# Five weights of two chained cross-attention layers, each loaded by one transfer of 1 MB instead of two of 512 KB

### Which function is being tuned?

```python
# layer 0: 16 heads of 32, B=4, 2048 queries and 154 keys of width 512, float32
Q = rmsnorm(x, g_q) @ Wq;  K = rmsnorm(ctx, g_c) @ Wk;  V = rmsnorm(ctx, g_c) @ Wv
attn = softmax(where(mask, Q K^T * 32**-0.5, -inf))
x = rmsnorm(x + (attn @ V) @ Wo, g_out)
# layer 1: 8 heads of 16, no norm of its inputs
X = x + (softmax(x W_q (ctx W_k)^T / 4) @ (ctx W_v)) @ W_o
out = relu(X @ w1.T + b1) @ w2.T + b2 + X
```

### What was edited?

Wk, Wv, Wo, W1 and W2 are each loaded by one transfer that covers all four chunks, at the place in the queue where the first of the two halves stood. One semaphore now counts for all four chunks. Wq keeps its two halves.

```diff
-        weight_in = {n: [sem(f"{n}_half{half}_in") for half in range(2)] for n in WEIGHTS}
+        weight_in = {n: [sem(f"{n}_in")] * 2 for n in WEIGHTS}
+        weight_in["wq"] = [sem(f"wq_half{half}_in") for half in range(2)]
...
+            def load_whole(n):
+
+                sp.dma_start(stage[n], BIG[n][0].rearrange("p (c n) -> p c n", n=D)).then_inc(weight_in[n][0], 16)
...
-            for n in range(2):
-                load_weight("wk", n)
-            load_weight("wv", 1)
+            load_whole("wk")
+            load_whole("wv")
             load_small("small_q")
-            load_weight("wv", 0)
-            load_weight("w1", 0)
+            load_whole("w1")
             load_x(1, 0)
             load_small("small_v")
             load_x(1, 1)
             spread_blocks0()
             load_small("small_k")
-            load_weight("w2", 0)
+            load_whole("w2")
             load_small("small_o")
             for n in range(3):
                 stack0(0, n)
-            load_weight("wo", 0)
-            load_weight("w2", 1)
-            load_weight("wo", 1)
+            load_whole("wo")
             for n in range(3):
                 spread_keys0(n)
-            load_weight("w1", 1)
             spread_keys1(0)
```

### What did one profiled run look like?

How to read it: one execution, slowest core, us unless ns; L and a number is a source line. 1 busy time by engine, 2 the same in 40 slices (tenths; PEclk the granted TensorE clock), 3 DMA queues, 4 the chain that set the end, 5 groups by cost and what they waited for, 6 DMA issues and landing times.

```text
span 219.9 us, 3421 instructions; the slowest of 8 cores (217.0 to 219.9 us)
## 1 busy us (share of the span) xinstructions
PE 200.0 (91%) x1282; PEld 91.2 (41%) x1282; DVE 155.0 (70%) x292; ACT 102.7 (47%) x179; POOL 60.6 (28%) x69
## 2 busy tenths in 40 slices
PE   5959999989787999769989999999999899999994
PEld 5954756975332222133332222334543322434441
DVE  6729686597799977994537679979868735686222
ACT  2666445901386644332875355655443455144400
POOL 3453224863013220152350002603660000054000
PEclk9985999999999999999999999999999999999999
DMA  5999905899921000750000100000001002002022
GB/s 126 172 310 290 292 25 84 179 207 285 179 70 32 9 0 3 171 118 1 3 0 24 48 3 1 0 3 0 0 13 54 7 3 88 7 1 98 0 95 95
DMA packets 12245, 17.04 MB, mean 77 GB/s; under 512 B 4116, under 2 KB 8516, under 8 KB 12228
## 3 DMA queue, kind: packets, MB, share of 16 engines
q1 hardware_dynamic: 12228, 16.81, 30.8%
HBM read 9.78 MB, written 2.10 MB: 54 GB/s over the span
## 4 chain that ended last, share of the span: by engine, by line
PE 64%; DVE 10%; DMA 10%; SPq 4%; ACT 3%; issue 3%; POOL 3%; ACTq 0%; DVEq 0%; POOLq 0%
PE bank L1293 36%; DMA AO<-wo 5%; DMA XF<-xt 4%; PE bank L1449 4%; PE bank L1455 4%; PE bank L1470 3%; SPq L354 3%; PE bank L1438 3%; PE bank L1411 2%; PE bank L1513 2%; PE bank L1547 2%; PE bank L1553 2%; DVE mx L993 2%; PE bank L1530 2%; POOL ry L496 1%
## 5 line engine op out<-in xcount | busy, mean ns | idle before, releaser
L993 DVE TENSOR_REDUCE mx<-bank 128x2 f32<-128x308 f32 x64 | 28.0, 472 | 8.9 <-PE bank L1411 8.5
L1293 PE MATMUL bank<-AT,WQ 128*128 128x512 f16 x108 | 28.3, 402 | 2.0 <-DVE sq L978 2.0
L638 ACT ACTIVATE Pr<-bank 128x512 f32<-128x512 f32 x32 | 18.0, 595 | 15.9 <-PE bank L1438 15.9
L1293 PE MATMUL bank<-AO,WO 128*128 128x512 f16 x96 | 22.4, 379 | 2.1 <-POOL AO L492 1.9
L1293 PE MATMUL bank<-HS,W 128*128 128x512 f16 x96 | 22.4, 379 | 0.0
L492 POOL TENSOR_TENSOR AO<-Ou,AO 128x512 f16<-128x512 f32 x8 | 9.6, 1209 | 40.2 <-ACT AO L658 40.2
L488 POOL TENSOR_TENSOR Qs<-sq,Qs 128x512 f16<-128x512 f32 x8 | 10.2, 1286 | 32.6 <-ACT Qs L628 32.6
L1411 PE MATMUL bank<-Kblk,Qs 128*128 128x308 f16 x64 | 16.2, 298 | 2.3 <-DVE mx L993 1.2
L1315 PE MATMUL bank<-ident 128*128 128x128 f32 x100 | 15.3, 312 | 2.5 <-POOL quad L454 2.5
L500 POOL TENSOR_TENSOR XF<-XF,vectors 128x512 f32<-128x512 f32 x8 | 8.7, 1111 | 31.9 <-DVE AT L1090 31.9
L1293 PEld LDWEIGHTS bank<-AT,WQ 128*128 128x128 f16 x108 | 11.0, 104 | 14.2 <-DVE sq L978 2.9
(11 more groups left out here) (177 smaller groups left out, 350.3 us busy)
## 6 DMA issues: line engine op xcount, KB each, us to landing
Qst<-Qs SPq DMA_DIRECT2D x24, 128.0 KB, 3.9
XF<-xt SPq DMA_DIRECT2D x4, 512.0 KB, 11.9
out<-outb SPq DMA_DIRECT2D x8, 256.0 KB, 2.0
Ou<-wq SPq DMA_DIRECT2D x2, 512.0 KB, 12.2
Pr<-wk SPq DMA_DIRECT2D x2, 512.0 KB, 12.8
Pr<-wv SPq DMA_DIRECT2D x2, 512.0 KB, 12.6
XS<-w1t SPq DMA_DIRECT2D x2, 512.0 KB, 10.1
HS<-w2t SPq DMA_DIRECT2D x2, 512.0 KB, 7.6
```

The lines of the kernel that those rows point to most:

```text
L638: act.activation(Pr[:, 4 * (g % 2) + j, :], bank("a", a, f"s{g}{j}")[:, :], ACT.Exp).then_inc(act_a[a], 1)
L993: dve.tensor_reduce(mx[:, s, 4 * m + 2 * half:4 * m + 2 * half + 2], bank("f", f, f"m{n}")[:, 0:UNIT].rearrange("p (h k) -> p h k", h=2), ...
L1293: ins = pe.matmul(dst, lhs(p, c), rhs(q, c), start=c == 0 and n == 0, stop=c == chunks - 1 and n == len(PASSES) - 1)
```

### How long did it take before?

| | |
|---|---|
| time before, median of 3 | 222.61 us (220.76 to 223.56) |
| the profiled execution's own time | 221.62 us |
| its span, slowest core (core 3) | 219.9 us |
| spans of the cores | 217.0 to 219.9 us |
| busy: PE, DVE, ACT, POOL | 91%, 70%, 47%, 28% of the span |
| hardware DMA queue | 16.81 MB, 12,228 packets, 30.8% of 16 engines |
| chain that ended last | PE 64%, DVE 10%, DMA 10% |
| of it, DMA of Wo and of x | 5% and 4% |

### What happened to the run time?

The edit cost 2.0% of the run time.

| | before | after |
|---|---|---|
| time, median | 222.68 us (220.76 to 223.56, 4 runs) | 227.60 us (225.36 to 228.86, 4 runs) |
| ratio to the kernel before | | 1.0199, 95% interval 1.0144 to 1.0255 |
| the profiled execution's own time | 221.62 us | 228.86 us |
| spans of its cores | 217.0 to 219.9 us | 216.4 to 227.1 us |
| hardware DMA queue | 12,228 packets, 30.8% of 16 engines | 11,508 packets, 27.7% |

The account below looks back on a forecast made before the run. Between 47 and 60 us ScalarE's program order and the weight loads were taken to bind the kernel. 2.7 - 0.5 + 0.8 = 3.0 us on 222.6 gave 225.6 us, range 221.3 to 228.8.

Parts of the forecast that it names:

- Wo's first cast waits for the whole, and no slack lies behind it: Between 47 and 60 us: Wo lands at about 56.9 instead of 54.20 us, so TensorE's 1.32 us wait grows by 2.7 us.
- W2's half is partly undrained when Wo comes: W2's second half, moved ahead of the query copies, still has 0.8 us to drain when Wo comes; wholly undrained, 227.6 us.
- The three weights of the start counted as nothing: Start: Wk's first chunk about a microsecond later, second token tile under 3 us later, ScalarE's idle time behind; counted as nothing.
- ScalarE's second wait: ScalarE's 3.47 us wait, up to 59.58 us, is nearly all off the path as VectorE and TensorE work; 0.5 us back.
- The strongest way to a time that is not slower: Longer rows and the missing half land all of Wo by 54.2 us; some 2 us come back, 220.6 us; no own chance.

### Why was the prediction right in its direction, and what it missed?

The main cause of the 2% is the place of one instruction, together with how much of a weight it waits for. ScalarE's program has the first cast of Wo ahead of the second token tile's row scale, and with Wo as one transfer that cast waits for all of it: its start moved from 53.0 to 56.1 us on the mean core and from 54.8 to 61.1 us on the latest, and from the first scores of the attention on every core runs the same 152 us. With all five weights whole and only that cast moved behind the row scale the kernel took 1.0004 of the kernel before (interval 0.9956 to 1.0051) where the change had 1.0199; the same edit in the kernel before gave 1.0039 (0.9993 to 1.0085), so it is no gain of its own.

Point by point, with the parts loaded whole one at a time:

- **Wo's first cast waits for the whole, and no slack lies behind it: right.** The forecast was 2.7 us more wait less 0.5 us given back, 2.2 us. Wo alone whole cost a ratio of 1.0108 (1.0037 to 1.0178), 2.4 us of 222.7. That the sizes agree so well is in part luck: the interval runs from 0.8 to 4.0 us, and the 2.7 us came from reading the second halves of W2 and Wo as landing evenly within 5.4 us, where on that core W2's half had landed at 55.4 us, 1.2 us after Wo's first half, and Wo's second 4.2 us after that.
- **W2's half is partly undrained when Wo comes: the mechanism seen, its price open.** The forecast was 0.8 us. W2 alone whole cost 1.0028 (0.9976 to 1.0080), 0.6 us and not clear of nothing. Its mechanism shows in the landings, where one chip ran both orders: with W2 in halves and the rest whole Wo's first cast came 6.9 us after its issue, with W2 whole too 9.1 us; with the other weights in halves the whole W2 made Wo's first half land 6.1 instead of 4.8 us after its issue (the 4.8 with the cast moved behind the row scale). Each is one profiled execution.
- **The three weights of the start counted as nothing: wrong, by a term whose place is not known.** Wk, Wv and W1 alone whole cost 1.0055 (1.0014 to 1.0096), 1.2 us. The forecast took ScalarE's idle time of 3.99 and 2.63 us as slack for all that the start would shift. Which wait there costs was not found: the first cast of Wk came later, but idle time ahead of the first row scale was left, and four cores took 153.9 to 155.2 us from their first scores to the end, where the kernel before took 152.0 to 152.9. In the changed kernel itself the start shows no loss on the mean core (first row scale at 24.2 instead of 24.1 us, Wo issued at 47.4 instead of 47.2 us), and with the cast of Wo moved, at 1.0004, nothing of it is seen.
- **ScalarE's second wait, 3.47 us for Wo's second half, is nearly all off the path, 0.5 us to come back: right in the main, too small on the core it was read from.** The wait went away. On core 3 before, the chain of waits ran through that second half, 12.0 us lay from row scale to scores and 152.9 us behind them; on the cores of the changed kernel whose clock did not fall it is 11.5 to 11.6 and 152.0 us, some 1.4 us less.
- **What the sum had no term for.** Behind TensorE's longer wait its clock fell on five of eight cores: one that stood still 2.41 us kept the granted clock at 1.00, one that stood still 2.85 us fell to 0.50, and reached its scores 1.8 us later from a row scale 0.1 us later. And the sum was made for one core, while the time is that of the slowest: the cast of Wo varied from core to core by more (51.9 to 61.1 us) than the change moved it (3.1 us on the mean core).

The forecast total was 3.0 us (225.6), with a range up to 228.8; measured were 4.9 us between the medians (227.6), 4.4 us by the ratio. The three parts add up to 1.08 + 0.28 + 0.55 = 1.91%, near the 1.99% of the whole, but each has an interval of 0.4 to 0.7 per cent to either side. Two pairs fit that sum within those intervals: all but Wo whole gave 1.0132, all but W2 whole 1.0134.

The strongest way to a time that is not slower, Wo whole by 54.2 us, came about on one core alone: it landed by 51.9 us there and the core took 216.4 us, the least of the sixteen profiled spans of the two kernels. It cannot carry the time while seven others are later.

### What carries over to other kernels?

A transfer is as early as what its first reader needs of it: ask which part of the data the in-order engine touches first, and what unrelated work stands behind that touch in the engine's program. Halving a weight let the first cast go early here, and where it can't be halved, the cast belongs behind the work that another engine is waiting for: that order took the loss from 1.0199 to 1.0004, though in the kernel with halves it gained nothing. For a program on eight cores read the wait on all of them: the largest decides.

The Trainium skill, "DMA: Bandwidth & Descriptors", section Bandwidth, advises to batch transfers to a mebibyte or more. The engines' share agrees (on the mean core the packets of the hardware queue took 27.5% of the span instead of 29.3%, 61 instead of 64 us), and the time went the other way.

### What did the runs show of the hardware?

- The same 1 MB transfer, issued at 45.2 to 49.1 us on eight cores, let its first cast start 6.7 to 12.0 us later. The casts then started 9.2 us apart, and with the cast on the path the spans lay 10.7 us apart.
- TensorE's clock did not go by the length of a wait alone. In the changed kernel it stayed at 1.00 after 2.41 us of standing still and fell to 0.50 after 2.85 us, for about 3 us, and 1.7 us were lost from scale to scores (13.2 against 11.5 us). With W2 alone whole it fell after 1.80 us on one core, and with Wo alone whole it stayed at 1.00 after 2.82 us on another.
- Where both halves of Wo were issued one directly behind the other, they landed 7.2 and 8.5 us after their own issues on the mean core; with W2's half between them, in the kernel before, it was 5.8 and 9.7 us. The first had all of W2 ahead of them and ran on another chip, so the order alone is not shown to make the difference.
